# Spare TensorE products, written and never read, between the turns of the last two attention steps

## The edit

`keep_running` issues full products (128 x 128 weights, 512 columns) into a PSUM bank. Four of them stand in front of each of the eight transposes of step 32, behind the wait for the bank, and write the bank that the transposes then overwrite. Two stand in each of the turns 7 to 13 of step 33, into a bank that is free there. 46 products in all; nobody reads them.

```diff
+            def keep_running(bank, count):
+
+                for _ in range(count):
+                    mm(psum[:, bank, :], sqh[:, K_, :], kop[:, kslot(NG - CHUNKS), :], start=True, stop=True)
...
                             pe.wait_ge(S["ct_done"], NG)
                         else:
                             pe.wait_ge(S["qtl_ready"], QT_AT[u])
+                        keep_running(bC, 4)
                         positions(0, QT_AT[u], bC)
+                    if s == NG + 1 and 6 < u < OUT_AT:
+                        keep_running(bA, 2)
                     if s == NG + 1 and u in RD_AT:
```

## What the kernel has to compute

```python
# layer 0, its attention (scores over the 4096 pixels of one image)
dot = jnp.einsum('bnd,bmd->bnm', q, k) / scale
dot = dot - (1.0 - mask) * 10000000000.0
dot = dot - jnp.max(dot, axis=-1, keepdims=True)
e = jnp.exp(dot) * mask
probs = e / (jnp.sum(e, axis=-1, keepdims=True) + 1e-10)
atten = jnp.einsum('bnm,bmd->bnd', probs, v)
...
# layer 1
energy = jnp.einsum('bci,bcj->bij', q, q)
d = jnp.sqrt(jnp.diagonal(energy, axis1=1, axis2=2))
energy = energy / (d[:, :, None] * d[:, None, :])
attn = jax.nn.softmax(energy, axis=-1)
out = jnp.einsum('bcj,bij->bci', q, attn)
```

## The kernel as it stood

| | |
|---|---|
| time, median of 3 runs | 2716.72 us (2714.65 to 2717.65) |
| the profiled execution, its own time | 2718.72 us |
| its span | 2717.0 us |
| mean granted TensorE clock | 0.984 |
| PE busy / DVE busy / ACT busy | 2607.2 us / 1354.9 us / 1232.3 us |
| granted clock by slices of 67.9 us, in tenths | 7 in the two from 1154.7 to 1290.6 us (the 18th and 19th), 9 or more elsewhere |

### Its profile

How to read it: one execution, slowest core, us unless ns; L and a number is a source line. 1 busy time by engine, 2 the same in 40 slices (tenths; PEclk the granted TensorE clock), 3 DMA queues, 4 the chain that set the end, 5 groups by cost and what they waited for, 6 DMA issues and landing times. The chain is left out here.

```text
span 2717.0 us, 34162 instructions
## 1 busy us (share of the span) xinstructions
PE 2607.2 (96%) x13220; PEld 1879.2 (69%) x13224; DVE 1354.9 (50%) x2147; ACT 1232.3 (45%) x2022; POOL 550.2 (20%) x567
## 2 busy tenths in 40 slices
PE   7999999999999999878999999999999999999998
PEld 5765556655665556434888778778888887887886
DVE  3355534564456624555255575564442646646623
ACT  2234443344333442344455555554555555555543
POOL 2111001000110010001112452442121234434311
PEclk9999999999999999877999999999999999999999
DMA  3000000000000000300000000001010000000001
GB/s 85 24 27 13 24 23 25 24 12 24 24 24 20 8 16 16 78 4 12 1 1 1 1 1 1 1 16 47 16 47 1 1 1 1 1 1 16 16 1 32
DMA packets 91006, 46.74 MB, mean 17 GB/s; under 512 B 5088, under 2 KB 90848, under 8 KB 90848
## 3 DMA queue, kind: packets, MB, share of 16 engines
q1 hardware_dynamic: 90848, 44.56, 5.9%
HBM read 27.78 MB, written 16.78 MB: 16 GB/s over the span
## 5 line engine op out<-in xcount | busy, mean ns | idle before, releaser
L1350 DVE TENSOR_TENSOR pg<-pexp,pg 128x1024 fp32r<-128x1024 f32 x256 | 321.8, 1257 | 580.3 <-ACT pg L937 580.3
L1100 DVE TENSOR_REDUCE mpart<-psum 128x2 f32<-128x1024 f32 (+1 forms) x288 | 335.7, 1166 | 371.8 <-PE psum L554 293.6
L897 ACT ACTIVATE prob<-psum 128x1024 f32<-128x1024 f32 (+1 forms) x288 | 282.3, 983 | 433.4 <-PE psum L586 301.1
L937 ACT ACTIVATE pg<-pexp 128x1024 fp32r<-128x1024 f32 x256 | 271.5, 1061 | 369.2 <-PE psum L449 367.4
L447 PE MATMUL psum<-pg,t_planes 128*128 128x512 f32 x1024 | 414.5, 405 | 2.4 <-DVE stash L1165 2.4
L448 PE MATMUL psum<-pg,t_planes 128*128 128x512 f32 x1024 | 404.7, 395 | 0.0
L449 PE MATMUL psum<-pg,t_planes 128*128 128x512 f32 x1024 | 404.3, 395 | 0.0
L927 ACT ACTIVATE pexp<-psum 128x1024 f32<-128x1024 f32 x192 | 196.3, 1022 | 202.5 <-PE psum L449 201.0
L447 PE MATMUL psum<-planes,w2h 128*128 128x512 f32 x576 | 263.0, 457 | 7.9 <-DVE planes L1073 4.4
L1460 POOL COPY kept<-pexp 128x512 f32<-128x512 f32 x192 | 114.3, 615 | 741.0 <-ACT pexp L927 741.0
L447 PE MATMUL psum<-xn_planes 128*128 128x512 f32 x640 | 257.6, 403 | 0.0
(11 more groups left out here) (223 smaller groups left out, 4220.0 us busy)
## 6 DMA issues: line engine op xcount, KB each, us to landing
xin<-in_x SPq DMA_DIRECT2D x32, 256.0 KB, 3.2
obuf<-in_x SPq DMA_DIRECT2D x32, 256.0 KB, 2.8
after_layer<-obuf SPq DMA_DIRECT2D x32, 256.0 KB, 2.2
xt_a<-after_layer SPq DMA_DIRECT2D x4, 1024.0 KB, 7.9
xt_b<-after_layer SPq DMA_DIRECT2D x4, 1024.0 KB, 10.0
out_x<-xt_a SPq DMA_DIRECT2D x16, 256.0 KB, 2.9
out_x<-xt_b SPq DMA_DIRECT2D x16, 256.0 KB, 2.9
prob<-in_L_conv_W SPq DMA_DIRECT2D x1, 1152.0 KB, 8.1
```

What stands on the lines that cost most here:

```text
L897: a(prob[:, e % 4, :, w0:], psum[:, exp_bank(g, i):exp_bank(g, i) + 2, w0:], ACT.Exp).then_inc(S["exp_done"], 1)
L937: a(Ph[:, n % 2], pexp[:, n % 2], ACT.Copy).then_inc(S["ph_ready"], 1)
L1100: red(mpart[:, 2 * tp:2 * tp + 2, kc], psum[:, bank:bank + 2, 0:width], AX.X, ALU.max).then_inc(S["s_drained"], 1)
L1350: tt(Pl[:, n % 2], pexp[:, n % 2], Ph[:, n % 2].bitcast(F32), ALU.subtract).then_inc(S["pl_ready"], 1)
```

## Forecast, written ahead of the run

No engine was taken as full; the bound was the ring through TensorE, ScalarE and VectorE in the last two attention steps. About +5 us in step 32 and +1 in step 33 gave 2722.5 us, range 2712 to 2732.

## Measured

New time over old: 1.0041, so close to no change.

The changed kernel takes 2728.39 us (median of 4 runs, 2725.03 to 2729.81) against 2716.18 us of the kernel before beside it (4 runs, 2714.65 to 2717.65): 1.0041 times as long, 95% interval 1.0029 to 1.0053. It is slower by 0.3 to 0.5%, some 11 us by this ratio (the two medians lie 12.2 us apart). The first profiled execution was the fastest of the four, 2725.03 us with a span of 2723.3 us, 6.3 us longer than the span of before.

A forecast was written before the change was run, and what follows sets the result against it.

The forecast's parts named there:

- the products don't fill idle time but follow it: Step 32: the spare products stand behind TensorE's wait for VectorE, so they follow its 1.91 us of idle time.
- The price of four products in a turn: Step 32: four products add 1.7 us to a turn at half clock, 0.9 us at full.
- a turn breaks even at full clock: Step 32: full clock gives back about 0.9 us of TensorE's part per turn, as much as four products cost.
- the strongest way to the other side: Products lift the clock early and hold it through both steps: 2713 us; faster by over 0.2% 0.18, within 0.2% 0.36.
- the clock would rise for part of the time: Steps 32 and 33: full clock only part of the time, so about +5 us in step 32, +1 in step 33.
- 3 to 6 us of products against perhaps 4 us given back: Step 33: 14 products cost 3 to 6 us; perhaps 4 us returns if the 0.67 clock becomes full.

## Review

### Why the prediction was right in its direction and half in its size

The time is 2728.39 us, 12.2 us more than before by the medians. The forecast was 2722.5 us, slower, within 2712 to 2732 us. That range reaches from 4 us below the time before to 16 us above it, so it says little that the time lies in it.

In step 32 each turn is a ring: TensorE transposes, ScalarE copies and squares, VectorE splits, and only then may the next transpose overwrite the bank. The main cause is that the products stand on that path, between the wait for VectorE and the transpose, and cost more than the clock they buy gives back. With the eight times four products of step 32 alone the kernel took 2726.05 us, 9.0 us more than before, and with the 14 of step 33 alone 2721.36 us, 4.3 us more.

**That the products don't fill idle time but follow it** was right. In the turn looked at, TensorE still idled 1.92 us for VectorE before it ran them, and its idle time on that wait in all of step 32 rose from 3.4 to 4.9 us. With the same products put in front of that wait the kernel took 2722.54 us, 3.5 us less than with them behind it, though still 5.5 us more than before.

**The price of four products in a turn, 1.7 us at half clock and 0.9 us at full,** was nearly right: 1.87 and 1.04 us.

**That a turn breaks even at full clock** was right. With eight products in a turn the clock was held at 1.00 for the last four turns of step 32, and there the rest of the turn was about 1.14 us shorter than at half clock: just what four products cost (1.04 us), and less than eight (1.97 us). The kernel with eight took 2729.94 us. So the strongest way to the other side, full clock held throughout, would have paid next to nothing in the turns of step 32 either.

**That the clock would rise for part of the time** was right, and the step that failed is the size drawn from it: +5 us in step 32 and +1 us in step 33, which measured +9.0 (interval about 5.4 to 12.2) and +4.3 us (1.4 to 6.2). In step 32 the granted clock was 0.80 and 0.73 in two profiles of the changed kernel, and 0.54 and 0.67 in two of the kernel before. The 32 products took 11 to 12 us from their starts to the transposes behind them, and of that the higher clock gave back 1 to 6 us, by which profiles are compared. In step 33 the forecast had 3 to 6 us of products against perhaps 4 us given back. The 14 products alone took 5.5 us of TensorE's time in their profile and made the kernel 4.3 us slower, so by the medians only about 1 us came back. Whether they lift the clock there is open: it was 0.81 over the step with them and 0.61 to 0.78 without.

**What the forecast did not see** is that the moment at which the clock rises moves from one execution to the next. In two profiles of the unchanged kernel step 33 took 28.6 and 34.1 us, because the clock rose for good near 1261 us in one and near 1273 us in the other. The two profiles of the changed kernel differ in the same way, by 7.0 us over both steps. Over the whole of step 33 the unchanged kernel had a clock of 0.78 in one and 0.61 in the other, so what a higher clock could give back there could not be read from one profile, as the forecast did.

The Trainium skill, "TensorE: Matmul & The Clock Gate", section "What's actually happening", says that the gate's schedule runs freely and does not start anew with the kernel, so that the point of the rise varies from run to run. The trace agrees in kind: the rise came at different points of the same program, though no run here shows that this is the reason. For this spread the same page of the Trainium skill gives half a microsecond either way. Here the two rises were some 12 us apart, and the measurement decides.

### What to carry to other kernels

A product that is there only to keep TensorE's clock up is free only in a wait: put it in front of the semaphore that TensorE would idle on, in a bank that is free by then, and not behind it. Even so it costs in every turn in which TensorE doesn't wait there; with the products of step 32 in front of the wait, this kernel was still 5.5 us slower than without any. Before that, work out what full clock is worth in one turn of the ring (here about 1.14 us, since ScalarE and VectorE hold the rest) and compare it with the price of the products at the lower clock, at which the first of them run (here 1.87 us). In a stretch where the clock changes, take more than one profile: the moment of the change moves, and a single profile can show an unusual case.

### What the runs showed of the hardware

A busier TensorE is not always the one with the higher clock: 7.68 us busy of 10 at a granted 0.50 in the kernel before, and 7.10 us of 10 at 1.00 with eight products in a turn (at half clock the same products keep it busy for longer). The granted clock was 0.54 over step 32 of the kernel before although the longest wait of TensorE there was 1.9 us.

The same program had the clock rise for good in step 33 at points some 12 us apart, and that step took 28.6 us in one execution and 34.1 us in the other: TensorE was busy for 25.7 and 31.6 us with the same 144 instructions.

A 128 x 128 by 512 product in 32-bit floats took 0.47 us in a group of four at half clock (1.87 us) and 0.25 us in a group of eight at full (1.97 us).
